# A bidirectional-WKV and gated-FFN kernel on one core: one sum between hidden tiles, one product ahead of another, a clamp and two scales moved

## The chip, the cores and the metric

One NeuronCore of one Trainium2 chip runs the whole kernel. The metric is the device time of one execution in microseconds (us), the median of several runs. The core's engines work side by side, each through its own list of instructions, and wait for each other on semaphores: PE (TensorE, matrix products into PSUM), DVE (VectorE) and ACT (ScalarE), which read SBUF and PSUM, POOL (GpSimd), and SP (SyncE), which issues most DMAs here.

## What is computed

The input x is 4 x 256 x 256 (batch, time, channel). The first stage runs a decayed sum over time in both directions, for exp(k) and exp(k)·v, and forms a quotient, where k = v = the side input and r = x:

```python
ek = exp(minimum(k, 30));  ekv = ek * v
# nf, df: a = a*decay + ekv_t, b = b*decay + ek_t, over time; nb, db: the same backwards
euk = exp(minimum(u + k, 30))
num = nf + nb - ekv + euk * v
den = df + db - ek + euk
y = sigmoid(r) * (num / maximum(den, 1e-8)) * (0.8 + 0.2 * tf)    # tf: one number a batch
```

The second stage is a gated feed-forward layer with 704 inner channels, whose output is added to x:

```python
g = (y @ gate_w.T) * gate_s;  u = (y @ up_w.T) * up_s
out = x + ((silu(g) * u) @ down_w.T) * down_s
```

## The kernel before

Channels lie on the 128 partitions, in two halves (HC = 2), time lies along the row. The four batches b = 0 to 3 pass through a pipeline written out by hand: what each engine does, and in which order, is the order of the calls in its part of the program, and an engine that waits holds up everything behind it. Arrays marked [b % 2] have two buffers.

Per batch, on DVE: clamp(b) makes kc, the side input capped at 30 (L411); forward(b) and backward(b) are the two scans over 128x1028 elements (L430, L439), each reading two SBUF arrays; den_sum (L454, here den) and num_sum (L460, here num) add the current position's term; quotient_parts makes y_hi (L479), prod (L482), rest (L485) and y_lo (L487), where y_hi and y_lo read the reciprocal from PSUM; hidden(b, j), here h(b, j), makes one of six tiles of the hidden layer from PSUM (L497). The product ekv = ek·v is made by DVE for batches 0 and 1 and by POOL for 2 and 3 (weigh_values, L209). POOL also does for batches 2 and 3 the cap (L229) and the bonus product euk·v (L234), and the gate product gated (L220), which needs num; result(b), a DMA from POOL's queue (L225), adds the finished output of batches 0 and 1 to x in memory. ACT does the exponentials (exp_k L269, exp_uk L274), silu (L326), the decay rows (L286), the reciprocal as Ln and Exp, the scaling of the down product (scale_down, L337), and loads a function table whenever it changes between silu and logarithm.

PE does, per batch, gate/up (L627; the y_hi part, then the y_lo part, six banks gu0 to gu5) and the down product (L644, six tiles, each as soon as its hidden tile is there). gate/up(b) comes behind the down product of batch b − 1 in PE's list; it waits for y_hi(b), and bank by bank for the hidden tiles of the batch before. silu(b, j) reads bank j when its y_lo part is done, and h(b, j) reads bank and silu. The scales gu_scale (gate_s and up_s times a number of the batch) are needed by silu(0, 0) and everything behind it.

POOL's list for b = 2 and 3 is: wait for silu(b − 2, 0); for b = 3 the gate product of batch 2; ekv(b); cap and bonus product of b; result(b − 2). At the end comes the gate product of batch 3. forward(b) waits for ekv(b), y_hi(b) for the gate product of b.

DVE's list around the change is: ekv(1), forward(1), tf (L559), bonuses(1) (L446), gu_scale (L562), clamp(3), backward(1), den(1), h(0, 0..5), num(1), gated(1), forward(2), quotient_parts(1), backward(2), den(2), num(2), h(1, 0..5), forward(3), quotient_parts(2), backward(3), and so on.

Of the kernel before, what the change touches and what calls it, by code (L numbers as in the profile page):

```python
# [9 lines left out]
P = 128  # L10
B, T, H, COND = 4, 256, 256, 64
# [29 lines left out]
def build(nc, x_in, k_in, chan_in, wgu_in, wd_in, out):  # L41
# [5 lines left out]
    with ExitStack() as ctx:  # L47
# [6 lines left out]
        def sem(name):  # L54
            return ctx.enter_context(nc.semaphore(name))
# [67 lines left out]
        out_s = sem("out_stored")  # L123
        zeros_s, ones_s, guard_s = sem("zeros_ready"), sem("ones_ready"), sem("guard_ready")
        csum_s = sem("cond_summed")
        scal_a, scal_v = sem("scalar_on_act"), sem("scalar_on_dve")
        gain_s, gscale_s = sem("gain_ready"), sem("gu_scale_ready")
        wsum_s, wcross_s, flag_s = sem("wsum_ready"), sem("wcross_ready"), sem("flag_ready")
# [33 lines left out]
        def col(c, n=1):  # L162
            return chan[:, c:c + n]
# [35 lines left out]
        @block.gpsimd  # L199
        def _(pool):  # L200
            nc.gpsimd.memset(ones[:, :], 1.0).then_inc(ones_s, 1)
            nc.gpsimd.memset(dk[:, :, 0::SEG], 0.0).then_inc(zeros_s, 1)
            nc.gpsimd.memset(ek[:, :, :, :, T:SEG], 0.0).then_inc(zeros_s, 1)
            nc.gpsimd.memset(guard[:, :], LN_GUARD).then_inc(guard_s, 1)
            nc.gpsimd.memset(gain_guard[:, :], GAIN_GUARD).then_inc(guard_s, 1)

            def weigh_values(b):
                pool.wait_ge(ek_s, HC * (b + 1))
                nc.gpsimd.tensor_tensor(ek[:, b, :, 1, 0:T], ek[:, b, :, 0, 0:T], k[:, b],  # L209
                                        ALU.mult).then_inc(ekv_s, 1)  # L210

            def row_ends(b):
                nc.gpsimd.tensor_scalar(
                    dk[:, b, 1:2 * ROW + 1].rearrange("p (c s t) -> p c s t", c=HC, s=2)[:, :, :, T - 1],
                    edge4[:, :, b:b + 1].broadcast_to([P, HC, 2]), 0.25, 1.0, ALU.mult, ALU.mult).then_inc(ends_s, 1)

            def gated(b):
                pool.wait_ge(num_s, b + 1)
                pool.wait_ge(gate_s, b - 1)
                nc.gpsimd.tensor_tensor(bonus[:, b % 2], bonus[:, b % 2], th[:, b], ALU.mult).then_inc(gated_s, 1)  # L220

            def result(b):
                pool.wait_ge(x_out_s, 16)
                pool.wait_ge(dscaled_s, HC * (b + 1))
                pool.dma_start(out[:, b], down_scaled[:, b], accum_op=ALU.add).then_inc(sum_s[b], 16)  # L225

            def bonuses(b):
                pool.wait_ge(euk_s, HC * (b + 1))
                nc.gpsimd.tensor_scalar(euk[:, b], euk[:, b], EXP_CAP, EXP_CAP, ALU.min, ALU.min).then_inc(cap_s, 1)  # L229

                if b == 2:
                    pool.wait_ge(gated_s, 2)
                pool.wait_ge(cap_s, b - 1)
                nc.gpsimd.tensor_tensor(bonus[:, b % 2], euk[:, b], k[:, b], ALU.mult).then_inc(bonus_s, 1)  # L234


            pool.wait_ge(scal_v, 1)
            nc.gpsimd.tensor_scalar(gain[:, 0], decay4[:, :, :], -0.0625, -0.25, ALU.mult, ALU.add).then_inc(gain_s, 1)
            pool.wait_ge(root_s, 1)
            nc.gpsimd.tensor_tensor(edge4[:, :, :], root[:, :, :], decay4[:, :, :], ALU.mult).then_inc(edge_s, 1)  # L240
            pool.wait_ge(edge_s, 1)
            for b in range(1, B):
                row_ends(b)
            for b in range(2, B):
                pool.wait_ge(sg_s, NJ * (b - 2) + 1)
                if b == 3:
                    gated(2)
                weigh_values(b)
                bonuses(b)
                result(b - 2)  # L250
            gated(B - 1)
            for j in range(ON_POOL):
                pool.wait_ge(hdn_s, NJ * (B - 1) + j + 1)
                nc.gpsimd.tensor_scalar(h_hi[:, SPLIT.index(B - 1), j], hdn[:, (B - 1) % 2, j], 1.0, 1.0, ALU.mult,  # L254
                                        ALU.mult).then_inc(hhi_p, 1)

        @block.scalar
        def _(act):
# [118 lines left out]
            for b in range(1, B):  # L377
                for j in range(NJ):
                    silu(b - 1, j)
                if b == 1:  # L380
                    tanhs(1)
                if b + 1 < B:
                    tanhs(b + 1)
                act.preload_act_table_set("natural_log_exp_and_others")  # L384
                if b < B - 1:
                    reciprocals(b)
                else:
                    reciprocals_last()
                if b + 1 < B:
                    gate(b + 1)  # L390
                if b == 1:
                    exp_k(3)
                    exp_uk(3)
                    decays(3)
                if b < B - 1:
                    scale_down(b - 1)
                act.preload_act_table_set("silu_and_others")  # L397
            for j in range(WHOLE, NJ):
                h_lead(B - 2, j)
# [8 lines left out]
        def _(dve):  # L408
# [12 lines left out]
            def forward(b, n=0):  # L421
                if b == 0:
                    dve.wait_ge(ekv_s, n + 1)
                    dve.wait_ge(dk1_s if n == 1 else dk0_s, 1)
                else:
                    dve.wait_ge(ekv_s, HC + b)
                    dve.wait_ge(dk_s, b)
                    dve.wait_ge(ends_s, b)
                c0, c1 = scans(b)[n]
                nc.vector.tensor_tensor_scan(flat(fwd, b % 2, c0, c1), dk[:, b, c0 * ROW:c1 * ROW],  # L430
                                             flat(ek, b, c0, c1), 0.0, ALU.mult, ALU.add).then_inc(fwd_s, 1)
# [39 lines left out]
            def quotient_parts(b):  # L471
                p = b % 2
                of = rec_last if b == B - 1 else rec
                dve.wait_ge(gated_s, b + 1)
                if b >= 2:
                    dve.wait_ge(gu_s, NJ * (b - 1))
                for c0, c1 in ((0, 1), (1, HC)) if b == B - 1 else ((0, HC),):
                    dve.wait_ge(rec_s, b + 1 + c0)
                    nc.vector.scalar_tensor_tensor(y_hi[:, p, c0:c1], of[:, c0:c1], REC_CAP, bonus[:, p, c0:c1],  # L479
                                                   ALU.min, ALU.mult).then_inc(yhi_s, 1)  # L480
                dve.wait_ge(yhi_s, b + (HC if b == B - 1 else 1))
                nc.vector.scalar_tensor_tensor(prod[:, p], den[:, p], DEN_FLOOR, y_hi[:, p].bitcast(F32),  # L482
                                               ALU.max, ALU.mult).then_inc(prod_s, 1)
                dve.wait_ge(prod_s, b + 1)
                nc.vector.tensor_tensor(rest[:, p], bonus[:, p], prod[:, p], ALU.subtract).then_inc(rest_s, 1)  # L485
                dve.wait_ge(rest_s, b + 1)
                nc.vector.scalar_tensor_tensor(y_lo[:, p], of[:, :, :], REC_CAP, rest[:, p],  # L487
                                               ALU.min, ALU.mult).then_inc(ylo_s, 1)
# [40 lines left out]
            for c in range(HC):  # L529
# [12 lines left out]
                else:  # L542
# [13 lines left out]
            weigh(0)  # L556
            weigh_values(1)
            forward(1)
            nc.vector.tensor_scalar(tf[:, 1], tf[:, 0], 0.05, 0.45, ALU.mult, ALU.add).then_inc(scal_v, 1)  # L559
            bonuses(1)  # L560
            dve.wait_ge(scal_v, 2)
            nc.vector.tensor_tensor(gu_scale[:, :, :], col(C_GS, 2 * NJ).unsqueeze(1).broadcast_to([P, B, 2 * NJ]),  # L562
                                    tf[:, 1].unsqueeze(2).broadcast_to([P, B, 2 * NJ]), ALU.mult).then_inc(gscale_s, 1)
            clamp(3)
            for b in range(1, B):
                backward(b)
                if b == 1:
                    weigh(1)
                    den_sum(1)
                    for j in range(NJ):  # L570
                        hidden(0, j)
                    num_sum(1)
                    gated(1)
                    forward(2)
                elif b == 2:
                    den_sum(2)
                    num_sum(2)
                    for j in range(NJ):
                        hidden(1, j)
                    forward(3)  # L580
                else:

                    for j in range(3):
                        hidden(2, j)
                    den_sum(3)
                    num_sum(3)
                    for j in range(3, NJ):
                        hidden(2, j)
                quotient_parts(b)
# [197 lines left out]
```

## Time and profile before

| | |
|---|---|
| median of 3 runs | 68.66 us (68.18 to 68.71) |
| profiled execution | 68.78 us, span 66.9 us (first to last instruction) |
| busy, share of the span | DVE 55.8 us (83%), ACT 49.9 (75%), PE 44.2 (66%), POOL 21.9 (33%) |
| granted TensorE clock, mean | 0.996 of full speed |

Engine busy shares are means over stages with different limits, so the argument goes by stage: the chain of waits names, step by step, what the end of the execution waited for; the timeline of an engine shows start and duration of each instruction. Two neighbours on one engine can overlap in the record by up to 0.1 us. An instruction that is issued and then held up shows as a longer duration, not as idle time.

### The profile page before, as it was taken

Reading aid. Unit: us, or ns where it says so; the run is one execution under the profiler, and the core shown is the slowest. Engines: PE = TensorE matmul, PEld = TensorE weight load, DVE = VectorE, ACT = ScalarE, POOL = GpSimd, SP = SyncE. Lnnn points to the kernel's source line nnn. Section 1 sums busy time; section 2 is a strip of 40 time slices with the busy share of each in tenths; the row PEclk is TensorE's granted clock in tenths of the full one; section 3 lists DMA queues with packets and bytes.
Section 4 is the critical chain, followed back from the end, with each engine's and each line's share of the span. In section 5 each row is a group of like instructions: output and inputs, shape, how many; then the busy total and the mean of one; then the engine's idle time right before and its main releaser. Section 6 shows DMA issues by size and latency. Waiting matters only on the chain.

```text
span 66.9 us, 905 instructions
## 1 busy us (share of the span) xinstructions
PE 44.2 (66%) x284; PEld 38.7 (58%) x284; DVE 55.8 (83%) x87; ACT 49.9 (75%) x90; POOL 21.9 (33%) x28
## 2 busy tenths in 40 slices
PE   0030000009996499997999499999999899998300
PEld 0020000007695499875999388599988599986100
DVE  0028999999999999999999999999996896999700
ACT  3448579999999999999999997093999945932000
POOL 3002000015000039599033599997007000860000
PEclk9999999999999999999999999999999999999998
DMA  0699999999889951000004700000920000000242
GB/s 0 192 168 204 417 406 420 420 316 359 239 126 277 421 239 43 0 0 0 5 0 38 113 21 0 0 0 0 121 36 0 0 0 0 10 0 0 82 162 79
DMA packets 3030, 8.22 MB, mean 123 GB/s; under 512 B 464, under 2 KB 720, under 8 KB 3024
## 3 DMA queue, kind: packets, MB, share of 16 engines
q1 hardware_dynamic: 2448, 7.47, 34.4%
q0 software_dynamic: 288, 0.52, 6.2%
q10 hardware_dynamic: 288, 0.14, 0.7%
q8 instruction: 4, 0.07, 0.4%
q14 instruction: 2, 0.02, 0.1%
HBM read 4.86 MB, written 1.57 MB: 96 GB/s over the span
## 4 chain that ended last, share of the span: by engine, by line
DVE 38%; PE 21%; ACT 19%; issue 8%; DMA 5%; POOL 2%; DVEq 1%
PE dn L644 8%; DVE fwd L430 8%; PE gu L627 8%; DVE ek L439 7%; DVE hdn L497 6%; DMA chan<-chan_in 5%; PE gu L656 4%; ACT wjunk L342 4%; DVE h_lo L506 2%; DVE bonus L460 2%; ACT L384 2%; ACT L362 2%; DVE res L518 2%; POOL h_hi L254 2%; DVE y_hi L479 2%
## 5 line engine op out<-in xcount | busy, mean ns | idle before, releaser
L644 PE MATMUL dn<-hdn,wd 128*128 128x256 f32 (+1 forms) x64 | 14.8, 383 | 1.0 <-DVE hdn L497 1.0
L644 PEld LDWEIGHTS dn<-hdn,wd 128*128 128x128 f32 (+1 forms) x64 | 11.7, 189 | 3.2 <-issue 1.8
L326 ACT ACTIVATE sg<-gu,gu_scale 128x256 f32<-128x256 f32 (+1 forms) x24 | 10.1, 474 | 2.7 <-PE gu L663 1.6
L497 DVE SCALAR_TENSOR_TENSOR hdn<-gu,gu_scale,sg 128x256 f32<-128x256 f32 (+1 forms) x24 | 10.5, 477 | 0.7 <-ACT sg L326 0.6
L610 PE MATMUL gu<-y_hi,wgu 128*128 128x256 f32 x8 | 3.8, 620 | 10.3 <-DVE y_hi L479 10.3
L439 DVE TENSOR_TENSOR_SCAN ek<-dk,fwd 128x1028 f32<-128x1028 f32 (+1 forms) x5 | 9.7, 1937 | 0.0
L430 DVE TENSOR_TENSOR_SCAN fwd<-dk,ek 128x1028 f32<-128x1028 f32 (+1 forms) x5 | 9.3, 1869 | 0.2
L610 PEld LDWEIGHTS gu<-y_hi,wgu 128*128 128x128 f32 x8 | 2.3, 318 | 10.8 <-issue 10.4
L627 PE MATMUL gu<-y_hi,wgu_hi 128*128 128x256 f32 x62 | 8.1, 285 | 0.4 <-DVE y_hi L479 0.4
L627 PE MATMUL gu<-y_lo,wgu_hi 128*128 128x256 f32 x66 | 8.3, 281 | 0.0
L627 PEld LDWEIGHTS gu<-y_hi,wgu_hi 128*128 128x128 f32 x62 | 7.5, 188 | 1.2 <-DVE y_hi L479 0.8
L627 PEld LDWEIGHTS gu<-y_lo,wgu_hi 128*128 128x128 f32 x66 | 7.9, 188 | 0.0
L229 POOL TENSOR_SCALAR euk<-euk 128x512 f32<-128x512 f32 x2 | 5.9, 2954 | 0.2
L209 POOL TENSOR_TENSOR ek<-ek,k 128x512 f32<-128x512 f32 x2 | 2.4, 1189 | 8.5 <-ACT sg L326 8.5
L234 POOL TENSOR_TENSOR bonus<-euk,k 128x512 f32<-128x512 f32 x2 | 4.7, 2352 | 0.9 <-DVE bonus L467 0.8
L220 POOL TENSOR_TENSOR bonus<-bonus,th 128x512 f32<-128x512 f32 x2 | 2.5, 1268 | 5.6 <-DVE bonus L460 3.8
L254 POOL TENSOR_SCALAR h_hi<-hdn 128x256 fp32r<-128x256 f32 x4 | 2.4, 605 | 5.8 <-DVE hdn L497 5.6
L384 ACT ACT_TABLE_LOAD x3 | 3.8, 1283 | 0.1
L397 ACT ACT_TABLE_LOAD x3 | 3.8, 1283 | 0.1
L527 DVE TENSOR_SCALAR kc<-k 128x256 f32<-128x256 f32 x2 | 0.5, 290 | 4.0 <-DMA k<-k_in 4.0
L274 ACT ACTIVATE euk<-k,chan 128x256 f32<-128x256 f32 x8 | 3.6, 496 | 0.0
L722 PE MATMUL dn<-chan,ones 64*128 64x4 f32 x2 | 0.6, 346 | 4.3 <-DMA chan<-chan_in 4.3
(76 smaller groups left out, 85.3 us busy)
## 6 DMA issues: line engine op xcount, KB each, us to landing
wgu<-wgu_in SPq DMA_DIRECT2D x2, 704.0 KB, 8.1
wgu_hi<-wgu SPq DMA_DIRECT2D x2, 704.0 KB, 4.8
k<-k_in SPq DMA_DIRECT2D x4, 256.0 KB, 6.1
x<-x_in SPq DMA_DIRECT2D x4, 256.0 KB, 8.7
wd<-wd_in SPq DMA_DIRECT2D x1, 768.0 KB, 6.5
wd_hi<-wd SPq DMA_DIRECT2D x1, 768.0 KB, 7.8
out<-x_in SPq DMA_DIRECT2D x1, 512.0 KB, 9.1
out<-down_scaled POOLq DMA_DIRECT2D x2, 256.0 KB, 4.4
```

What stands on the lines that cost most here:

```text
L229: nc.gpsimd.tensor_scalar(euk[:, b], euk[:, b], EXP_CAP, EXP_CAP, ALU.min, ALU.min).then_inc(cap_s, 1)
L234: nc.gpsimd.tensor_tensor(bonus[:, b % 2], euk[:, b], k[:, b], ALU.mult).then_inc(bonus_s, 1)
L254: nc.gpsimd.tensor_scalar(h_hi[:, SPLIT.index(B - 1), j], hdn[:, (B - 1) % 2, j], 1.0, 1.0, ALU.mult, ALU.mult).then_inc(hhi_p, 1)
L326: nc.scalar.activation(sg[0:rows, j], gu[j][0:rows, 0], ACT.Silu, scale=gu_scale[0:rows, b, j:j + 1]).then_inc(sg_s, 1)
L384: act.preload_act_table_set("natural_log_exp_and_others")
L397: act.preload_act_table_set("silu_and_others")
L430: nc.vector.tensor_tensor_scan(flat(fwd, b % 2, c0, c1), dk[:, b, c0 * ROW:c1 * ROW], flat(ek, b, c0, c1), 0.0, ALU.mult, ALU.add).then_in ...
L439: nc.vector.tensor_tensor_scan(flat(ek, b, c0, c1)[:, ::-1], dk[:, b, 1 + c0 * ROW:1 + c1 * ROW][:, ::-1], flat(fwd, b % 2, c0, c1)[:, ::- ...
L497: nc.vector.scalar_tensor_tensor(hdn[0:rows, b % 2, j], up, gu_scale[r0:P, b, NJ + j:NJ + j + 1], sg[0:rows, j], ALU.mult, ALU.mult).then_ ...
L610: nc.tensor.matmul(gu[0][:, s], wgu[:, c, s], y_hi[:, 0, c].bitcast(F32), start=s == 0 and c == 0, stop=False)
L627: last = nc.tensor.matmul(gu[j][:, s], w_gu[:, c, 2 * j + s], as_read(part[:, b % 2, c]), start=first and s == 0 and c == 0, stop=final an ...
L644: last = nc.tensor.matmul(dn[:, c], wd[0:rows, j, c * P:(c + 1) * P], hdn[0:rows, b % 2, j], start=j == 0 and c == 0, stop=j == NF and c = ...
```

## The change

The two small operations that make gu_scale leave DVE, where they stood around bonuses(1), and go to POOL behind row_ends, where they wait for rest(0). clamp(3) leaves its place ahead of backward(1) and comes behind y_hi(1), ahead of prod(1). On ACT, exp_k(3), which needs clamp(3), comes behind scale_down(0). On POOL, ekv(3) comes ahead of the gate product of batch 2. On DVE, num(2) comes behind three of batch 1's hidden tiles instead of ahead of all six. The ekv products of POOL count on a semaphore of their own.

```diff
--- before.py
+++ after.py
@@ -123,6 +123,8 @@
         out_s = sem("out_stored")
         zeros_s, ones_s, guard_s = sem("zeros_ready"), sem("ones_ready"), sem("guard_ready")
         csum_s = sem("cond_summed")
+        ekv_p = sem("ekv_ready_on_gpsimd")
+        scal_p = sem("scalar_on_gpsimd")
         scal_a, scal_v = sem("scalar_on_act"), sem("scalar_on_dve")
         gain_s, gscale_s = sem("gain_ready"), sem("gu_scale_ready")
         wsum_s, wcross_s, flag_s = sem("wsum_ready"), sem("wcross_ready"), sem("flag_ready")
@@ -207,7 +209,7 @@
             def weigh_values(b):
                 pool.wait_ge(ek_s, HC * (b + 1))
                 nc.gpsimd.tensor_tensor(ek[:, b, :, 1, 0:T], ek[:, b, :, 0, 0:T], k[:, b],
-                                        ALU.mult).then_inc(ekv_s, 1)
+                                        ALU.mult).then_inc(ekv_p, 1)
 
             def row_ends(b):
                 nc.gpsimd.tensor_scalar(
@@ -241,11 +243,19 @@
             pool.wait_ge(edge_s, 1)
             for b in range(1, B):
                 row_ends(b)
+
+            pool.wait_ge(scal_a, 3)
+            pool.wait_ge(rest_s, 1)
+            nc.gpsimd.tensor_scalar(tf[:, 1], tf[:, 0], 0.05, 0.45, ALU.mult, ALU.add).then_inc(scal_p, 1)
+            pool.wait_ge(chan_s, 16)
+            pool.wait_ge(scal_p, 1)
+            nc.gpsimd.tensor_tensor(gu_scale[:, :, :], col(C_GS, 2 * NJ).unsqueeze(1).broadcast_to([P, B, 2 * NJ]),
+                                    tf[:, 1].unsqueeze(2).broadcast_to([P, B, 2 * NJ]), ALU.mult).then_inc(gscale_s, 1)
             for b in range(2, B):
                 pool.wait_ge(sg_s, NJ * (b - 2) + 1)
+                weigh_values(b)
                 if b == 3:
                     gated(2)
-                weigh_values(b)
                 bonuses(b)
                 result(b - 2)
             gated(B - 1)
@@ -389,11 +399,12 @@
                 if b + 1 < B:
                     gate(b + 1)
                 if b == 1:
-                    exp_k(3)
                     exp_uk(3)
                     decays(3)
                 if b < B - 1:
                     scale_down(b - 1)
+                if b == 1:
+                    exp_k(3)
                 act.preload_act_table_set("silu_and_others")
             for j in range(WHOLE, NJ):
                 h_lead(B - 2, j)
@@ -423,7 +434,10 @@
                     dve.wait_ge(ekv_s, n + 1)
                     dve.wait_ge(dk1_s if n == 1 else dk0_s, 1)
                 else:
-                    dve.wait_ge(ekv_s, HC + b)
+                    if b == 1:
+                        dve.wait_ge(ekv_s, HC + 1)
+                    else:
+                        dve.wait_ge(ekv_p, b - 1)
                     dve.wait_ge(dk_s, b)
                     dve.wait_ge(ends_s, b)
                 c0, c1 = scans(b)[n]
@@ -478,6 +492,8 @@
                     dve.wait_ge(rec_s, b + 1 + c0)
                     nc.vector.scalar_tensor_tensor(y_hi[:, p, c0:c1], of[:, c0:c1], REC_CAP, bonus[:, p, c0:c1],
                                                    ALU.min, ALU.mult).then_inc(yhi_s, 1)
+                if b == 1:
+                    clamp(3)
                 dve.wait_ge(yhi_s, b + (HC if b == B - 1 else 1))
                 nc.vector.scalar_tensor_tensor(prod[:, p], den[:, p], DEN_FLOOR, y_hi[:, p].bitcast(F32),
                                                ALU.max, ALU.mult).then_inc(prod_s, 1)
@@ -556,12 +572,7 @@
             weigh(0)
             weigh_values(1)
             forward(1)
-            nc.vector.tensor_scalar(tf[:, 1], tf[:, 0], 0.05, 0.45, ALU.mult, ALU.add).then_inc(scal_v, 1)
             bonuses(1)
-            dve.wait_ge(scal_v, 2)
-            nc.vector.tensor_tensor(gu_scale[:, :, :], col(C_GS, 2 * NJ).unsqueeze(1).broadcast_to([P, B, 2 * NJ]),
-                                    tf[:, 1].unsqueeze(2).broadcast_to([P, B, 2 * NJ]), ALU.mult).then_inc(gscale_s, 1)
-            clamp(3)
             for b in range(1, B):
                 backward(b)
                 if b == 1:
@@ -574,8 +585,10 @@
                     forward(2)
                 elif b == 2:
                     den_sum(2)
+                    for j in range(3):
+                        hidden(1, j)
                     num_sum(2)
-                    for j in range(NJ):
+                    for j in range(3, NJ):
                         hidden(1, j)
                     forward(3)
                 else:
```

## Rows read from the trace of the kernel before

**Rows 1.** Chain of waits, from 37.86 us: start, duration (us), engine, tile, line.

```profile
37.86 5.61 PE dn L644 x24
...
43.47 5.11 PE gu L627 x42
...
52.58 2.84 PE gu L656 x22
```

**Rows 2.** Timeline of PE, gate/up(2): start us, us, engine, line, operation, count.

```profile
43.40 2.84 PE L627 MATMUL gu<-y_hi,wgu_hi 128*128 128x256 f32 x22
```

**Rows 3.** Timeline of DVE, 28 to 48 us.

```profile
28.43 2.29 DVE L430 TENSOR_TENSOR_SCAN fwd<-dk,ek 128x1028 f32<-128x1028 f32 x1
30.75 0.69 DVE L479 SCALAR_TENSOR_TENSOR y_hi<-rec,bonus 128x512 fp32r<-128x512 f32 x1
31.48 0.86 DVE L482 SCALAR_TENSOR_TENSOR prod<-den,y_hi 128x512 f32<-128x512 f32 x1
...
33.71 2.29 DVE L439 TENSOR_TENSOR_SCAN ek<-dk,fwd 128x1028 f32<-128x1028 f32 x1
36.03 0.69 DVE L454 SCALAR_TENSOR_TENSOR den<-euk,ek 128x512 f32<-128x512 f32 x1
36.64 0.68 DVE L460 TENSOR_TENSOR bonus<-bonus,ek 128x512 f32<-128x512 f32 x1
37.24 2.56 DVE L497 SCALAR_TENSOR_TENSOR hdn<-gu,gu_scale,sg 128x256 f32<-128x256 f32 x6
39.91 2.30 DVE L430 TENSOR_TENSOR_SCAN fwd<-dk,ek 128x1028 f32<-128x1028 f32 x1
42.24 0.69 DVE L479 SCALAR_TENSOR_TENSOR y_hi<-rec,bonus 128x512 fp32r<-128x512 f32 x1
...
43.69 0.69 DVE L485 TENSOR_TENSOR rest<-bonus,prod 128x512 f32<-128x512 f32 x1
...
45.02 2.66 DVE L439 TENSOR_TENSOR_SCAN ek<-dk,fwd 128x1028 f32<-128x1028 f32 x1
```

**Rows 4.** Timeline of DVE ahead of and at backward(1).

```profile
20.50 0.68 DVE L446 SCALAR_TENSOR_TENSOR bonus<-euk,k 128x512 f32<-128x512 f32 x1
...
21.22 0.42 DVE L411 TENSOR_SCALAR kc<-k 128x512 f32<-128x512 f32 x1
21.55 2.29 DVE L439 TENSOR_TENSOR_SCAN ek<-dk,fwd 128x1028 f32<-128x1028 f32 x1
```

**Rows 5.** Timeline in narrow windows: silu(0,0) on ACT, h(0,0) on DVE.

```profile
23.96 0.48 ACT L326 ACTIVATE sg<-gu,gu_scale 128x256 f32<-128x256 f32 x1
...
24.49 0.48 DVE L497 SCALAR_TENSOR_TENSOR hdn<-gu,gu_scale,sg 128x256 f32<-128x256 f32 x1
```

**Rows 6.** Timeline of POOL, 24 to 46 us.

```profile
24.52 1.20 POOL L209 TENSOR_TENSOR ek<-ek,k 128x512 f32<-128x512 f32 x1 [8.46 <-ACT sg L326]
...
28.60 3.19 POOL L234 TENSOR_TENSOR bonus<-euk,k 128x512 f32<-128x512 f32 x1 [0.85 <-DVE bonus L467]
...
34.61 1.06 POOL L225 DMA_DIRECT2D out<-down_scaled  x1 [2.82 <-ACT down_scaled L337]
...
37.47 1.27 POOL L220 TENSOR_TENSOR bonus<-bonus,th 128x512 f32<-128x512 f32 x1 [1.79 <-ACT sg L326]
38.70 1.18 POOL L209 TENSOR_TENSOR ek<-ek,k 128x512 f32<-128x512 f32 x1
...
44.02 1.51 POOL L234 TENSOR_TENSOR bonus<-euk,k 128x512 f32<-128x512 f32 x1
```

**Rows 7.** Timeline of ACT, 30 to 36 us; the last is silu(1,0) alone.

```profile
30.64 0.90 ACT L269 ACTIVATE ek<-kc,log_gain 128x256 f32<-128x256 f32 x2
...
33.18 0.81 ACT L337 ACTIVATE down_scaled<-dn,chan 128x256 f32<-128x256 f32 x2
...
35.30 0.47 ACT L326 ACTIVATE sg<-gu,gu_scale 128x256 f32<-128x256 f32 x1
```

**Rows 8.** Timeline in a narrow window: the first half of y_hi(3) on DVE.

```profile
52.10 0.42 DVE L479 SCALAR_TENSOR_TENSOR y_hi<-rec_last,bonus 128x256 fp32r<-128x256 f32 x1 [0.75 <-ACT rec_last L317]
```

## The prediction

> **What bounds the kernel.** I read the busy table first, then the chain of waits from its end backwards, then DVE, ACT and POOL one by one in the timeline. DVE is the fullest engine in the table. Over the stretch that matters, the chain from 37.86 us on is one long run of PE: batch 1's down product, then batch 2's gate/up product, which begins the moment the first ends; ScalarE's part and y_hi(3) follow, and PE takes up batch 3 at 52.58 [rows 1]. So a step ahead of 37.86 counts only by what it does to two starts: that of the down product, and that of gate/up(2), 43.40 [rows 2]. Before 37.86 DVE sets the pace: one operation follows the other from backward(2) to the first hidden tile h(1,0), 37.24 [rows 3]. The start of gate/up(2) has a second condition, y_hi(2): it ends at 42.24 + 0.69 = 42.93 [rows 3], and PE needs 0.06 more (y_hi(3)'s first half ends at 52.10 + 0.42 = 52.52, PE goes at 52.58 [rows 1, 8]): 42.99, so it is 0.41 us early.
>
> **Removed ahead of backward(1): worth nothing.** Behind the bonus product of batch 1 (20.50), DVE loses gu_scale (21.22 − 20.50, less the 0.60 from such an operation's start to the next, = 0.12) and clamp(3) (21.22 to 21.55, 0.33) [rows 4], and ahead of it the 4-column scale operation, which is smaller still. backward(1) and what follows come 0.45 earlier or a little more, up to h(0,0). That one waits for silu(0,0), which ends at 23.96 + 0.48 = 24.44; h(0,0) starts at 24.49 [rows 5]. ScalarE works without a gap there and waits for nothing that moves. At most 0.05 is left, and I take 0, because the other five tiles follow their silu in the same way. From h(0,0) to y_hi(1) at 30.75, DVE keeps its times. If the silus were not in the way, the whole 0.45 would pass to y_hi(1).
>
> **The two scale operations on GpSimd: nothing.** They start behind rest(0), near 16.6, and GpSimd has nothing to do until 24.52; it sat idle for 8.46 us [rows 6]. Bounds: more than nothing, and less than two of its 128x512 products, 2 x 1.2 = 2.4 us. Even the upper one ends near 19, far ahead of silu(0,0), which needs the scales. A product of theirs could hold up DVE's ekv(1) behind y_lo(0); the 0.45 that DVE gains there covers that, and with the cover gone it would cost some tenths. The new semaphore for ekv(2) and ekv(3) only changes what is counted.
>
> **exp_k(3) behind scale_down(0): nothing.** It exchanges places on ScalarE with the two scalings at 33.18, so these come some 0.8 earlier (two exponentials of 0.9 in sum) [rows 7]. GpSimd's DMA of result(0) moves from 34.61 to about 33.8 and ends near 34.9, before GpSimd's next step is released; no other queue is passed. exp_k(3) needs clamp(3), which is done near 32 against a start near 33.1. That DMA lay wholly inside backward(2), which kept 2.29, so I give it no price from either side [rows 3, 6].
>
> **A price that the trace already shows.** DVE operations that read two SBUF tensors stall beside GpSimd's 128x512 product. bonus(2) starts at 28.60 during forward(2), takes 3.19 where ekv(3) takes 1.18, and so did its work only after the scan's end at 30.72; it ends at 31.79. prod(1), issued at 31.48, takes 0.86 instead of 0.69: it really began at 31.65. bonus(3) waits in the same way for rest(2) to end at 44.38; backward(3), issued at 45.02, takes 2.66 instead of 2.29, so it began at 45.39 [rows 3, 6]. Twice the product held DVE off until 0.14 before its recorded end, and for 0.93 (30.72 to 31.65) and 1.01 us (44.38 to 45.39). Operations that read PSUM, as y_hi and hidden, ran beside it undisturbed.
>
> **clamp(3) behind y_hi(1): +0.33.** It is issued near 31.36, while bonus(2) still holds. It does 512 elements in 0.42 where the others need 0.69 [rows 3, 4], and no row has it beside GpSimd. Lower bound: it runs at once, its 0.33 fills the hold that prod(1) waited out before, and prod(1) ends 0.04 later. Upper bound: it waits to the recorded end of the product, 31.79, and prod(1) ends 0.47 later. I take the wait to 31.65 that the nearest row, prod(1), shows: clamp 31.65, prod 31.98, end 32.67 against 32.34, +0.33. The Trainium skill ("Advanced Engine Details and Errata", VectorE Performance Modes) says that the double-rate fp32 mode uses the second port, which is shared with GpSimd. By that rule the clamp waits; by the row alone, +0.04 would stand as well.
>
> **ekv(3) ahead of the gate product: +0.94.** In the kernel before, GpSimd stood at the gate product for batch 2 until num(2) was there (37.47), so ekv(3) ran at 38.70 beside hidden tiles [rows 6]. Now it waits only for silu(1,0), which ends at 35.30 + 0.47 = 35.77 [rows 7]; released after 0.08, as ekv(2) was behind silu(0,0) [rows 5, 6], it is asked for at 35.85. backward(2) runs from 34.04 to 36.33 by then (33.71 + 0.33, 2.29). So ekv(3) waits for the scan and begins at its end, as bonus(2) did; den(2), two SBUF tensors, needs the scan's result and is issued 0.03 later, at 36.36. It stands behind the product for 0.97 − 0.03 = 0.94 (mean of the two holds). Queued behind it on DVE: h(1,0..2), for which PE waits. Lower bound 0, if den(2) comes first; upper bound 1.08, the mean of 1.07 and 1.15 to the recorded ends.
>
> **num(2) behind h(1,2): −0.60.** h(1,0) no longer follows num(2) (start to start 0.60, from 36.64 to 37.24). PE takes 0.93 us a tile of the down product, so the later h(1,3) is covered.
>
> **The sum.** h(1,0), and with it the down product: −0.60 + 0.33 + 0.94 = +0.67; PE is free for gate/up(2) at 43.40 + 0.67 = 44.07. forward(3) stood at 39.91; the six tiles end at 37.24 + 2.56 = 39.80, and unheld it would have gone at 39.83, as it waited for ekv(3) (38.70 + 1.18 = 39.88) [rows 3, 6]. num(2) still lies ahead of it, so it goes at 39.83 + 0.33 + 0.94 = 41.10, 1.19 late; y_hi(2) is ready for PE at 42.99 + 1.19 = 44.18. That is later than 44.07, and sets the start: 44.18 − 43.40 = **+0.78**. The gate product ends near 41.2, ahead of y_hi(2). backward(3)'s own wait behind bonus(3) moves along. Later, DVE is 1.19 late against 0.78 of the chain: 0.41, less than the 0.75 that it sat idle before y_hi(3) [rows 8]. So 0.78 reaches the end. The profiled execution took 68.78 us (span 66.9 and 1.88 around it), 0.12 above the median of 68.66: 68.78 + 0.78 = 69.56, as a median 69.44; I say 69.45.
>
> **The rivals.**
> A. *den(2) does not wait.* For it: no row has a two-tensor DVE operation right behind a scan while GpSimd stands ready. Against it: bonus(2) and bonus(3) both began at once when the operation ahead ended. Then h(1,0) comes 0.27 earlier (clamp waits) or 0.56 (it doesn't), forward(3) goes at 40.16 or 39.87, and y_hi(2) sets gate/up(2): 43.24 or 42.95, that is −0.16 or −0.45: 68.50 or 68.21. The point from which it decides: with the clamp's +0.33 the time falls only if den(2) is held for under 0.16. This is the case on the other side, and also the one in which most of the tile's lead is not used.
> B. *den(2) waits, the clamp runs free.* −0.60 + 0.04 + 0.94 = +0.38 for the down product, forward(3) at 40.81, y_hi(2) for PE at 43.89: +0.49, 69.15. For it: the clamp reads one tensor; against it: its doubled rate.
> C. *The product holds DVE to its recorded end.* Clamp +0.47, den(2) +1.08: h(1,0) at 38.19, num(2) done near 40.1, the gate product 40.2 to 41.5 (1.27 [rows 6]) holds forward(3) until 41.50, 1.59 late; y_hi(2) for PE at 44.58: +1.18, 69.84. Against it: prod(1) and backward(3) both began 0.14 before the recorded end. The Trainium skill ("SBUF — State Buffer", SBUF: two separate sides) calls the shared port pair an exclusive lock, held for the full instruction. By that rule C's time would stand; the rows put the release 0.14 earlier.
>
> **How the numbers follow.** Forecast 0.47, A 0.25, B 0.20, C 0.08. The range goes from 68.4, with which part of A is in, to 69.8, just under C; the forecast's own is 69.25 to 69.65. A measurement of this kernel tells about 1% (0.69 us) from no change: slower means above 69.35, faster below 67.97. Slower: two thirds of the forecast, C and a little of B, 0.41. Faster: a small part of A, 0.06. Within 1%: the rest, 0.53.
>
> **What would show it.** den(2) recorded with 1.6 us instead of 0.69, ekv(3) starting near 35.85 and ending near 37.4, clamp(3) at 0.7; the down product at 38.53 instead of 37.86; gate/up(2) at 44.2 and released by y_hi(2). A den(2) of 0.69 overturns the forecast, and with h(1,0) at 36.97 or earlier A holds. A clamp of 0.42 means B or the lower end of A. If h(0,0) starts well before 24.49, the gain written off at backward(1) was real.

## The result, and the profile after

| | before | after |
|---|---|---|
| median of 4 runs | 68.47 us (68.18 to 68.71) | 69.37 us (69.02 to 69.66) |
| ratio to before, as estimated from the runs | 1 | 1.0117, 95% interval 1.0067 to 1.0168 |
| profiled execution, its span | 68.78, 66.9 us | 69.66, 67.8 us |
| busy DVE, ACT, PE, POOL | 55.8, 49.9, 44.2, 21.9 us | 56.6, 50.1, 45.6, 22.7 us |

The kernel is slower by 1.2% (the quotient of the two medians alone is 1.013); the forecast was 69.45 us. In the profiled execution the first input landed later: DVE began at 4.16 us, against 4.01 before. The kernels below, some of them built on the old one and some on the changed one, began anywhere from 4.02 to 4.22, so this is taken as no part of the change, and 0.15 is to be taken off each time of after before it is compared with before.

The chain of waits of the changed kernel, the pieces that answer to [rows 1] (start, duration, engine, tile, line):

```profile
38.58 5.61 PE dn L657 x24
...
44.23 5.23 PE gu L640 x42
...
53.46 2.84 PE gu L669 x22
```

The down product starts 0.57 later than before (38.58 − 0.15 − 37.86). Before, gate/up(2) started at 43.40 [rows 2]; net of the offset its delay is 44.23 − 0.15 − 43.40 = 0.68, so 0.11 more than that of the down product. The chain shows no gap there, but the weight loads do (PEld; weights are loaded ahead of the products that use them):

```profile
44.23 2.65 PEld L640 LDWEIGHTS gu<-y_hi,wgu_hi 128*128 128x128 f32 x22 [0.44 <-DVE y_hi L493]
```

They waited for y_hi(2), which ends at 43.48 + 0.69 = 44.17 in the next view.

The timeline of DVE in the changed kernel, for [rows 3] and for h(0,0) in [rows 5]:

```profile
24.62 2.61 DVE L513 SCALAR_TENSOR_TENSOR hdn<-gu,gu_scale,sg 128x256 f32<-128x256 f32 x6 [0.43 <-ACT sg L336]
...
31.53 0.71 DVE L422 TENSOR_SCALAR kc<-k 128x512 f32<-128x512 f32 x1
...
32.16 0.68 DVE L498 SCALAR_TENSOR_TENSOR prod<-den,y_hi 128x512 f32<-128x512 f32 x1
...
34.21 2.29 DVE L453 TENSOR_TENSOR_SCAN ek<-dk,fwd 128x1028 f32<-128x1028 f32 x1
...
36.53 1.50 DVE L468 SCALAR_TENSOR_TENSOR den<-euk,ek 128x512 f32<-128x512 f32 x1
...
37.96 1.26 DVE L513 SCALAR_TENSOR_TENSOR hdn<-gu,gu_scale,sg 128x256 f32<-128x256 f32 x3
...
41.15 2.30 DVE L444 TENSOR_TENSOR_SCAN fwd<-dk,ek 128x1028 f32<-128x1028 f32 x1
...
43.48 0.69 DVE L493 SCALAR_TENSOR_TENSOR y_hi<-rec,bonus 128x512 fp32r<-128x512 f32 x1
...
44.21 0.69 DVE L498 SCALAR_TENSOR_TENSOR prod<-den,y_hi 128x512 f32<-128x512 f32 x1
...
44.94 0.69 DVE L501 TENSOR_TENSOR rest<-bonus,prod 128x512 f32<-128x512 f32 x1
```

Three things are to be seen. h(0,0) starts with 0.43 us of idle DVE ahead of it, at 24.47 net of the offset, as before: the early work saved there went into this gap. clamp(3) takes 0.71, not 0.42, and prod(1) is no longer stretched. And den(2) takes 1.50 where it took 0.69; h(1,0) follows it.

The timeline of POOL, for [rows 6]:

```profile
17.24 0.27 POOL L252 TENSOR_TENSOR gu_scale<-chan,tf 128x48 f32<-128x48 f32 x1
...
28.77 3.19 POOL L236 TENSOR_TENSOR bonus<-euk,k 128x512 f32<-128x512 f32 x1 [0.88 <-DVE bonus L481]
...
33.97 1.06 POOL L227 DMA_DIRECT2D out<-down_scaled  x1 [2.02 <-ACT down_scaled L347]
...
36.03 1.46 POOL L211 TENSOR_TENSOR ek<-ek,k 128x512 f32<-128x512 f32 x1 [1.00 <-ACT sg L336]
...
39.89 1.28 POOL L222 TENSOR_TENSOR bonus<-bonus,th 128x512 f32<-128x512 f32 x1 [2.41 <-DVE bonus L474]
...
41.26 3.92 POOL L231 TENSOR_SCALAR euk<-euk 128x512 f32<-128x512 f32 x1
```

ekv(3) starts at 36.03, inside backward(2), which ends at 34.21 + 2.29 = 36.50, and takes 1.46 instead of 1.18. It ends at 37.49. den(2) really began 0.69 before its end, at 36.53 + 1.50 − 0.69 = 37.34, that is 0.15 before ekv(3)'s recorded end: nearly the 0.14 of prod(1) and backward(3) before.

### The profile page after: what moved, and what is told of

Same layout as the page of the kernel before. It is cut to its first block, busy times and chain, and to the rows that moved or that the text cites. A ratio compares the mean times of both kernels' runs of the same rounds, so it can differ in the third digit from the quotient of the medians.

```text
span 67.8 us, 908 instructions
## 1 busy us (share of the span) xinstructions
PE 45.6 (67%) x284; PEld 40.0 (59%) x284; DVE 56.6 (84%) x85; ACT 50.1 (74%) x90; POOL 22.7 (33%) x30
## 3 DMA queue, kind: packets, MB, share of 16 engines
HBM read 4.86 MB, written 1.57 MB: 95 GB/s over the span
## 4 chain that ended last, share of the span: by engine, by line
ACT 29%; DVE 27%; PE 21%; issue 9%; DMA 5%; POOL 2%; DVEq 1%
PE dn L657 8%; PE gu L640 8%; DVE hdn L513 6%; ACT wjunk L352 6%; DMA chan<-chan_in 5%; DVE fwd L444 5%; PE gu L669 4%; DVE ek L453 3%; ACT dk L296 3%; ACT euk L284 2%; DVE h_lo L522 2%; ACT sg L336 2%; ACT ek L279 2%; ACT L394 2%; ACT L386 2%
## 5 line engine op out<-in xcount | busy, mean ns | idle before, releaser
L640 PE MATMUL gu<-y_hi,wgu_hi 128*128 128x256 f32 x62 | 9.3, 309 | 0.4 <-DVE y_hi L493 0.4
L640 PEld LDWEIGHTS gu<-y_hi,wgu_hi 128*128 128x128 f32 x62 | 8.6, 212 | 1.4 <-DVE y_hi L493 1.2
L468 DVE SCALAR_TENSOR_TENSOR den<-euk,ek 128x512 f32<-128x512 f32 x4 | 3.6, 890 | 0.1
```

Source lines behind the costliest of these rows:

```text
L640: last = nc.tensor.matmul(gu[j][:, s], w_gu[:, c, 2 * j + s], as_read(part[:, b % 2, c]), start=first and s == 0 and c == 0, stop=final an ...
```

## Experiments

Theory: GpSimd's product ekv(3), begun at the end of backward(2), holds den(2), and clamp(3) pays in full because it waits for bonus(2). Rivals: the moved num(2) or the clamp alone make DVE late; the removed and moved small work counts by itself. Ratios are to the kernel before, with 95% intervals.

### ekv(3) behind den(2)

In the changed kernel:

```diff
             for b in range(2, B):
                 pool.wait_ge(sg_s, NJ * (b - 2) + 1)
+                if b == 3:
+                    pool.wait_ge(den_s, b)
                 weigh_values(b)
```

> The changed kernel, with one wait more: GpSimd starts ekv(3) only when den(2) is done, so beside hidden tiles. Theory (GpSimd's product holds den(2), which reads two SBUF tensors): den(2) takes 0.69 instead of 1.50, h(1,0) starts some 0.8 earlier against its own start of the span, y_hi(2) sets gate/up(2); the time falls from 1.012 of the kernel before to 0.997 (-0.2 us against before, from -0.16 of the prediction's rival A). Rival 1 (DVE is late because of clamp(3) and the tile order): den(2) is only a longer record, the time stays near 1.01. Rival 2 (the start of the kernel is later by some 0.15 whatever is done): 0.999 to 1.000.

Measured: 68.42 us, ratio 0.9970 (0.9943 to 0.9996). Its timeline (DVE began at 4.07):

```profile
36.42 0.69 DVE L470 SCALAR_TENSOR_TENSOR den<-euk,ek 128x512 f32<-128x512 f32 x1
...
37.26 1.18 POOL L211 TENSOR_TENSOR ek<-ek,k 128x512 f32<-128x512 f32 x1 [2.33 <-DVE den L470]
...
38.21 0.77 DVE L476 TENSOR_TENSOR bonus<-bonus,ek 128x512 f32<-128x512 f32 x1
...
43.40 2.86 PE L642 MATMUL gu<-y_hi,wgu_hi 128*128 128x256 f32 x22
```

One added wait takes the whole loss away: den(2) is back at 0.69, gate/up(2) at 43.34 net of 0.06 of offset. ekv(3) now lies beside the hidden tiles and holds only num(2), which is issued near its end, by 0.09 (0.77 for 0.68). The loss was the hold on den(2).

### The same, with clamp(3) back ahead of backward(1)

```diff
             bonuses(1)
+            clamp(3)
             for b in range(1, B):
 ...
-                if b == 1:
-                    clamp(3)
                 dve.wait_ge(yhi_s, b + (HC if b == B - 1 else 1))
```

> As the run before, and clamp(3) goes back ahead of backward(1), where DVE has 0.43 us to spare before h(0,0). Theory: the clamp at its new place costs the full 0.33 behind y_hi(1), at the old one nothing; h(1,0) comes 0.6 ahead of the kernel before, y_hi(2) 0.04 to 0.08 ahead, gate/up(2) at y_hi(2): -0.4 us, 0.994 of the kernel before. Rival (the clamp only fills the hold that prod(1) waited out anyway, +0.04): no gain against the run before, both at the same ratio.

Measured: 68.08 us, ratio 0.9922 (0.9895 to 0.9949). Its timeline (DVE began at 4.18):

```profile
21.20 0.42 DVE L424 TENSOR_SCALAR kc<-k 128x512 f32<-128x512 f32 x1
...
24.64 2.63 DVE L513 SCALAR_TENSOR_TENSOR hdn<-gu,gu_scale,sg 128x256 f32<-128x256 f32 x6
...
43.21 2.84 PE L641 MATMUL gu<-y_hi,wgu_hi 128*128 128x256 f32 x22
```

At the old place the clamp takes 0.42, and h(0,0) still starts when silu(0,0) lets it. gate/up(2) is at 43.04 net of 0.17, 0.30 earlier than in the run before. So the clamp behind y_hi(1) cost nearly all of its 0.33.

### The clamp's move alone

The kernel before, with the clamp and exp_k(3) moved as in the change.

```diff
-            clamp(3)
             for b in range(1, B):
 ...
+                if b == 1:
+                    clamp(3)
                 dve.wait_ge(yhi_s, b + (HC if b == B - 1 else 1))
```

> The kernel before, with clamp(3) behind y_hi(1) and exp_k(3) behind scale_down(0), nothing else. Theory: clamp recorded at 0.7 (held by bonus(2) until 31.65), prod(1) at 0.69, and backward(2), den(2), num(2), h(1,0) 0.33 later; the down product and gate/up(2) follow: +0.33 us, 1.005 of the kernel before. Rival (fills the hold): +0.04, 1.000.

Measured: 69.06 us, ratio 1.0057 (1.0030 to 1.0083), or +0.39 us. Its timeline (DVE began at 4.22):

```profile
28.81 3.19 POOL L234 TENSOR_TENSOR bonus<-euk,k 128x512 f32<-128x512 f32 x1 [0.87 <-DVE bonus L468]
...
31.57 0.71 DVE L412 TENSOR_SCALAR kc<-k 128x512 f32<-128x512 f32 x1
...
37.79 2.57 DVE L500 SCALAR_TENSOR_TENSOR hdn<-gu,gu_scale,sg 128x256 f32<-128x256 f32 x6
```

bonus(2) ends at 28.81 + 3.19 = 32.00. The clamp, issued at 31.57, ends at 32.28: it was held for 0.29 (0.71 − 0.42), and so began at 31.86, again 0.14 before the product's recorded end. h(1,0) is 0.34 late (37.79 − 0.21 − 37.24). The clamp reads one SBUF tensor, in 0.42 where the others take 0.69, and waits as the operations with two do.

### ekv(3)'s move alone

```diff
                 pool.wait_ge(sg_s, NJ * (b - 2) + 1)
+                weigh_values(b)
                 if b == 3:
                     gated(2)
-                weigh_values(b)
```

> The kernel before, with ekv(3) ahead of the gate product of batch 2 on GpSimd, nothing else. Theory: ekv(3) starts at 35.9 during backward(2), goes on at its end at 36.00, den(2) is held for 0.8 to 0.94 and recorded at 1.5; num(2), h(1,0), the down product and gate/up(2) are all 0.8 to 0.9 later: +0.85 us, 1.012. Rival (no hold, or one that DVE wins): den(2) at 0.69, forward(3) no longer waits for ekv(3), 0.00 to -0.08 us, 0.999 to 1.000.

Measured: 69.35 us, ratio 1.0110 (1.0070 to 1.0151). Its timeline (DVE began at 4.04):

```profile
33.74 2.29 DVE L439 TENSOR_TENSOR_SCAN ek<-dk,fwd 128x1028 f32<-128x1028 f32 x1
...
35.90 1.18 POOL L209 TENSOR_TENSOR ek<-ek,k 128x512 f32<-128x512 f32 x1 [0.20 <-ACT sg L326]
...
36.07 1.57 DVE L454 SCALAR_TENSOR_TENSOR den<-euk,ek 128x512 f32<-128x512 f32 x1
```

den(2) is held for 0.88 (1.57 − 0.69) with nothing else changed. Here ekv(3) starts 0.13 before the scan ends (36.03) and keeps its 1.18: its first 0.13 runs under the scan at no cost.

### num(2)'s move alone

```diff
                     den_sum(2)
+                    for j in range(3):
+                        hidden(1, j)
                     num_sum(2)
-                    for j in range(NJ):
+                    for j in range(3, NJ):
                         hidden(1, j)
```

> The kernel before, with num(2) behind three of batch 1's hidden tiles, nothing else (ekv(3) stays behind the gate product). Theory: h(1,0) and the down product come 0.60 earlier, but num(2) ends near 38.5, the gate product near 39.9, ekv(3) near 41.1, and forward(3) waits for it: 1.2 us late, y_hi(2) at PE near 44.2 against 43.40: +0.8 us, 1.012 of the kernel before, with DVE idle for more than 1 us before forward(3). So the tile order alone loses as much as it does with ekv(3) ahead. Rival (forward(3) and y_hi(2) have room): the 0.60 passes to gate/up(2), 0.991.

Measured: 69.32 us, ratio 1.0109 (1.0053 to 1.0165). Its timeline (DVE began at 4.04):

```profile
39.95 1.18 POOL L209 TENSOR_TENSOR ek<-ek,k 128x512 f32<-128x512 f32 x1
...
41.16 2.30 DVE L430 TENSOR_TENSOR_SCAN fwd<-dk,ek 128x1028 f32<-128x1028 f32 x1 [1.28 <-POOL ek L209]
...
44.23 2.83 PE L629 MATMUL gu<-y_hi,wgu_hi 128*128 128x256 f32 x22 [1.29 <-DVE y_hi L479]
```

The down product starts early (37.33), but ekv(3), behind the late gate product, keeps forward(3) waiting for 1.28, and PE idles 1.29 ahead of gate/up(2). Either half of the pair costs as much alone as the whole change. The tile order needs ekv(3) ahead of the gate product, and ekv(3) there needs a place where no two-tensor operation of DVE is due.

### A fill in ekv(3)'s place, and a half product

The first fills an unused array where ekv(3) began, with ekv(3) behind den(2); the second makes ekv(3) in halves, the second half behind den(2).

```diff
+                if b == 3:
+                    nc.gpsimd.memset(blank[:, :], 0.0)
+                    pool.wait_ge(den_s, b)
                 weigh_values(b)
```

```diff
+                    nc.gpsimd.tensor_tensor(ek[:, b, 0, 1, 0:T], ek[:, b, 0, 0, 0:T], k[:, b, 0],
+                                            ALU.mult).then_inc(ekv_p, 1)
+                    pool.wait_ge(den_s, b)
+                    nc.gpsimd.tensor_tensor(ek[:, b, 1, 1, 0:T], ek[:, b, 1, 0, 0:T], k[:, b, 1],
+                                            ALU.mult).then_inc(ekv_p, 1)
```

> The changed kernel, with ekv(3) behind den(2) as in the first run, and at the place where ekv(3) began a fill of an unused 128x1024 array by GpSimd: an operation that reads nothing from SBUF and lies beside the end of backward(2) and den(2). If what holds DVE is that GpSimd reads SBUF, den(2) takes 0.69 and the time is that of the first run, 0.997. If any GpSimd operation with a tensor in SBUF holds a DVE operation with two SBUF tensors, den(2) is recorded well above 0.69 (up to 1.5) and the time comes near 1.005 to 1.012.

> The changed kernel, with ekv(3) in two products of 128x256: the first where ekv(3) was, the second behind den(2). Theory (the hold lasts as long as the product): den(2) is held for about 0.3 instead of 0.81 and recorded near 1.0; h(1,0) comes 0.5 earlier than in the changed kernel, the time lies between it and the first run, near 1.003. Rival (a fixed price for handing over between the engines, whatever the size): den(2) at 1.5, 1.011.

Measured: fill 68.34 us, 0.9972 (0.9936 to 1.0008); half product 68.76 us, 1.0038 (1.0002 to 1.0075). The timeline of the kernel with the fill:

```profile
36.03 0.95 POOL L258 MEMSET blank<- 128x1024 f32 x1 [0.97 <-ACT sg L340]
...
36.56 0.69 DVE L472 SCALAR_TENSOR_TENSOR den<-euk,ek 128x512 f32<-128x512 f32 x1
```

And of the one with the half product:

```profile
35.96 1.00 POOL L212 TENSOR_TENSOR ek<-ek,k 128x256 f32<-128x256 f32 x1 [1.00 <-ACT sg L343]
...
36.46 1.06 DVE L475 SCALAR_TENSOR_TENSOR den<-euk,ek 128x512 f32<-128x512 f32 x1
```

The fill, which writes 1024 columns of SBUF and reads nothing, runs beside the scan and beside den(2), and neither waits. Half the product holds den(2) for 0.37 (1.06 − 0.69), the whole one for 0.81. So neither a busy GpSimd nor its writing holds DVE here; the product does, which reads two SBUF arrays, and for as long as it runs. Handing over has no price of its own to be seen. Reading SBUF is not enough by itself: GpSimd's cap, in the last section, reads one array and holds nothing.

### Hidden tiles ahead of den(2)

The changed kernel, with clamp(3) back ahead of backward(1), and

```diff
-                    den_sum(2)
                     for j in range(3):
                         hidden(1, j)
+                    den_sum(2)
                     num_sum(2)
```

> The changed kernel, with clamp(3) back ahead of backward(1) and h(1,0..2) ahead of den(2), so that hidden tiles, which read PSUM, lie beside ekv(3) without any added wait. Theory: h(1,0) at 36.03 without a hold, the down product at 36.9, as soon as PE is free; den(2) near 37.2 at 0.69; y_hi(2) is 0.08 ahead of the kernel before and sets gate/up(2): -0.45 us, 0.993, as in the second run, and the tile's further lead (0.5 us) is not used. Rival (the down product's start passes to the end): -0.9 us, 0.987.

Measured: 67.86 us, ratio 0.9902 (0.9867 to 0.9936), faster than both kernels. Its timeline (DVE began at 4.13):

```profile
35.99 1.20 POOL L211 TENSOR_TENSOR ek<-ek,k 128x512 f32<-128x512 f32 x1 [0.99 <-ACT sg L336]
...
36.04 1.24 DVE L511 SCALAR_TENSOR_TENSOR hdn<-gu,gu_scale,sg 128x256 f32<-128x256 f32 x3
...
36.86 5.54 PE L656 MATMUL dn<-hdn,wd 128*128 128x256 f32 x24
...
37.20 0.68 DVE L468 SCALAR_TENSOR_TENSOR den<-euk,ek 128x512 f32<-128x512 f32 x1
...
42.89 2.86 PE L639 MATMUL gu<-y_hi,wgu_hi 128*128 128x256 f32 x22 [0.49 <-DVE y_hi L493]
```

ekv(3) lies beside hidden tiles without any wait added, den(2) is at 0.69, and the down product starts as soon as PE is free. Of that lead 0.49 is lost in front of gate/up(2), which waits for y_hi(2). That is 42.89 − 0.12 − 43.40 = 0.63 ahead of the kernel before, more than the 0.45 expected: y_hi(2) came 0.21 early (42.15 − 0.12 against 42.24), not 0.08. The time alone does not part the theory's 0.993 from the rival's 0.987, since the interval holds both; the 0.49 does.

### The scales' move alone

The kernel before, with the two scale operations on GpSimd behind rest(0), as in the change's diff.

> The kernel before, with the two scale operations on GpSimd behind rest(0), nothing else (the ekv products of GpSimd count on a semaphore of their own, as in the changed kernel). Theory: backward(1) and den(1) come 0.17 earlier, h(0,0) still waits for silu(0,0), so nothing comes to the end: 1.000 of the kernel before, with some 0.1 us of DVE idle ahead of h(0,0). Rival (the removed DVE work counts, as DVE is the fullest engine): -0.17 us, 0.9975.

Measured: 68.71 us, ratio 1.0009 (0.9985 to 1.0034). Its timeline (DVE began at 4.02):

```profile
23.71 0.69 DVE L467 SCALAR_TENSOR_TENSOR den<-euk,ek 128x512 f32<-128x512 f32 x1
...
24.48 2.61 DVE L510 SCALAR_TENSOR_TENSOR hdn<-gu,gu_scale,sg 128x256 f32<-128x256 f32 x6
```

den(1) ends at 24.40, h(0,0) waits until 24.48. DVE work ahead of this silu is not on the path.

### forward(3) behind the quotient of batch 2

On top of the run with the tiles ahead of den(2):

```diff
-                    forward(3)
 ...
                 quotient_parts(b)
+                if b == 2:
+                    forward(3)
```

> As the run with h(1,0..2) ahead of den(2), and forward(3) goes behind the quotient parts of batch 2, so that y_hi(2) no longer stands behind that scan. It tells whether the 0.49 us that PE still idles before gate/up(2) can be had. Theory: y_hi(2) then waits for the reciprocal (near 40.8) and gate/up(2) starts as soon as PE is free, 0.9 ahead of the kernel before; but DVE idles for 1 us ahead of y_hi(2), bonus(3) holds rest(2), and forward(3), backward(3) and den(3) come later, den(3) near 50.9, so the logarithm of batch 3 waits for it: +0.1 to +0.2 us against the kernel before, 1.002. Rival (den(3) has room): -0.9 us, 0.987.

Measured: 70.66 us, ratio 1.0265 (1.0205 to 1.0324); both numbers expected were wrong. Its timeline, and below it the table by stretches (busy time and instructions by engine, then granted clock, DMA share and rate):

```profile
41.92 1.65 POOL L236 TENSOR_TENSOR bonus<-euk,k 128x512 f32<-128x512 f32 x1
...
42.32 2.84 PE L640 MATMUL gu<-y_hi,wgu_hi 128*128 128x256 f32 x22
...
42.45 1.67 DVE L499 TENSOR_TENSOR rest<-bonus,prod 128x512 f32<-128x512 f32 x1
...
49.91 5.38 PE L657 MATMUL dn<-hdn,wd 128*128 128x256 f32 x16 [2.17 <-DVE hdn L511]
...
51.18 0.91 ACT L324 ACTIVATE lnd<-den,guard 128x256 f32<-128x256 f32 x2 [1.51 <-DVE den L468]
```

```profile
core 0: us, PE busy (x) PEld busy (x) DVE busy (x) ACT busy (x) POOL busy (x), PEclk, DMA share, GB/s
...
47.00:50.00 3.00, 0.83 (x8) 0.66 (x7) 2.97 (x4) 2.65 (x5) 0.00 (x0) 1.00 0.06 10
50.00:52.00 2.00, 2.00 (x6) 1.68 (x7) 2.00 (x5) 0.82 (x3) 0.16 (x1) 0.60 0.00 0
52.00:54.00 2.00, 2.00 (x6) 1.55 (x6) 1.85 (x6) 1.98 (x4) 1.10 (x1) 0.54 0.00 0
54.00:56.00 2.00, 2.00 (x14) 1.84 (x14) 1.93 (x4) 0.72 (x3) 0.00 (x0) 1.00 0.00 0
```

gate/up(2) did start early, 42.32 against 43.40 [rows 2], and bonus(3) held rest(2) for 0.98 (1.67 − 0.69), as the theory had it. den(3) came late, and the logarithm waited 1.51 for it. But PE idled for 2.17 ahead of batch 2's down product, whose first hidden tile now stood behind both scans, and its granted clock then fell to 0.60 and 0.54 (1.2 GHz for most of 50 to 54 us, 2.4 GHz after): the 16 matmuls took 5.38 us against 3.62 before the change, and batch 3 began late. That third price was in neither expectation.

## Why the prediction was right, and where it was off

- *Removed ahead of backward(1): worth nothing.* Right: 0.43 us of DVE idle stands in front of h(0,0), and the scales alone give 1.0009.
- *Scales on GpSimd, exp_k(3) and the DMA: nothing.* Right: gu_scale is done at 17.51, the DMA starts at 33.97 inside the time before ekv(3) is released. The exchange on ScalarE was not tried apart from the clamp.
- *clamp(3): +0.33 by waiting.* Right: recorded at 0.71 (0.7 forecast), den(2) issued 0.35 late net of the offset; alone it costs 0.39 us. Rival B falls with it. The Trainium skill ("Advanced Engine Details and Errata", VectorE Performance Modes) says that the second VectorE port, which the double-rate mode for fp32 uses, is shared with GpSimd and that the two block each other; the trace agrees, with 0.71 beside the product and 0.42 away from it.
- *ekv(3) is asked for inside backward(2) and goes first; den(2) waits.* Right in place and order, and rival A falls: ekv(3) started at 36.03, 35.88 net, against 35.85 forecast. The size is the term that was off: 0.81 instead of 0.94. It was the mean of two holds by the bonus product, carried over to ekv(3). Of the 0.13 too much, 0.04 comes from the mean: the hold behind a scan was 0.93, the one of 1.01 stood behind rest(2). Nearly all the rest is that ekv(3) ended 0.99 after its scan, where bonus(2) ended 1.07 after its own. Why is not shown. It may be the product itself: not held, ekv(3) takes 1.18, where the gate product of the same size takes 1.27 [rows 6]; but no run has the bonus product unheld.
- *num(2): −0.60, and the sum.* h(1,0) came 0.57 later (0.67 forecast), forward(3) 1.09 (1.19), gate/up(2) 0.68 (0.78): the 0.13 too much of the hold, less 0.02 of the clamp, goes through every line. That y_hi(2) sets gate/up(2) was right: PE starts at 44.23, 0.06 behind y_hi(2)'s end, as forecast, and the weight loads wait for it. By the down product alone PE could have gone at about 44.12: in the kernel before and in the run with the clamp's move gate/up(2) starts 5.54 behind the down product's start (43.40 − 37.86, 43.95 − 38.41), and 38.58 + 5.54 = 44.12.
- *The end.* 0.68 of the chain, a little more behind it (y_hi(3) at 52.98, 0.73 net) and the 0.15 of offset make the profiled execution's +0.88; the forecast for it was +0.78, without the offset. The medians differ by 0.90, or by 0.71 from the 68.66 that the forecast started from. That the median comes within 0.08 of 69.45 is in part luck: the four runs spread from 69.02 to 69.66, and whether the others also began late no trace shows. It lies only 0.02 above the 69.35 from which the prediction speaks of slower, and that case had a chance of 0.41, less than no clear change with 0.53.
- *Rival C, a hold to the recorded end.* It falls: den(2) began 0.15 before it. The Trainium skill ("SBUF — State Buffer", SBUF: two separate sides) has the lock bind a DVE operation with two SBUF inputs only against a GpSimd operation that reads SBUF; the runs with the fill (0.69) and the product (1.50) agree, the cap in the last section (0.69 beside it) does not. That the lock lasts for the full instruction they do not show.

## What to carry to other kernels

Before a GpSimd operation is moved, look at what VectorE runs at the moment when it is released: here a product of 1.2 us beside hidden tiles from PSUM cost nothing, and at the end of a scan it cost 0.8 us of the path. Where such a product waits behind a scan, the next VectorE operation with two SBUF tensors came after it in every run here; put work that reads PSUM there, as the run at 0.9902 does without any wait. Work taken off the fullest engine ahead of a wait for another engine was worth nothing here, and the clamp moved behind that wait cost 0.33, so small operations are better left ahead of it.

## What was not expected of the hardware

Not every GpSimd operation that reads SBUF held VectorE. The cap of batch 3 in the changed kernel ran from 41.26 to 45.18, the first part of it behind forward(3), which ends at 43.45; prod(2) (44.21) and rest(2) (44.94), each with two SBUF tensors, took 0.69 beside it, as everywhere. In the run with ekv(3)'s move alone the cap began 1.07 ahead of forward(3), and both took their usual time side by side:

```profile
39.68 1.93 POOL L229 TENSOR_SCALAR euk<-euk 128x512 f32<-128x512 f32 x1
...
40.75 2.30 DVE L430 TENSOR_TENSOR_SCAN fwd<-dk,ek 128x1028 f32<-128x1028 f32 x1
```

So a cap issued behind the start of a scan took twice its time, and a cap that was already running held nothing. Why, when the products hold DVE, was not tried.

A PE that idled for 2.17 us in front of a product then ran at a granted clock of 0.54 to 0.60 for 4 us; the idle times of 1.29, 1.37 and 1.84 us in other kernels, ahead of a product, were not followed by a lower clock (1.00 from 36 to 54 us with num(2)'s move alone, from 38.5 to 53.3 us in the changed kernel, and from 38 to 56 us with ekv(3)'s move alone, where PE idled for 1.84 ahead of the down product).
